# The second attention and the last layer's gate, regrouped over single tiles

**Profiler page.** The page is one execution under the profiler, slowest core; times in us unless marked ns, Lnnn a source line. Parts: engine busy times, 40 slices in busy tenths (PEclk is TensorE's granted clock), DMA queues, the critical chain, the costliest instruction groups (busy, mean ns, idle before and its releaser), DMA issues.

```text
span 1188.7 us, 19411 instructions
## 1 busy us (share of the span) xinstructions
PE 978.4 (82%) x6712; PEld 900.6 (76%) x6713; DVE 748.5 (63%) x1710; ACT 551.0 (46%) x1246; POOL 378.4 (32%) x327
## 2 busy tenths in 40 slices
PE   2769998779998599999999999965645149999993
PEld 2659997669997399999999999964533138898993
DVE  5679886569886657543433443445756848886771
ACT  2548776648775433334444444325533024444440
POOL 3530001530001403734333242264120034554542
PEclk9879999979999799999999999995777559999997
DMA  9700000010000311223322333131042023446421
GB/s 335 244 1 1 1 1 2 1 49 2 1 2 1 96 44 41 103 89 111 110 85 70 110 114 113 38 110 49 10 174 77 0 108 103 114 114 173 123 34 20
DMA packets 44774, 88.32 MB, mean 74 GB/s; under 512 B 7074, under 2 KB 37858, under 8 KB 42402
## 3 DMA queue, kind: packets, MB, share of 16 engines
q0 software_dynamic: 10896, 36.84, 11.0%
q1 hardware_dynamic: 27618, 43.38, 10.8%
q10 hardware_dynamic: 6192, 7.21, 1.8%
HBM read 56.68 MB, written 30.21 MB: 73 GB/s over the span
## 4 chain that ended last, share of the span: by engine, by line
PE 72%; DVE 13%; POOL 4%; ACT 4%; issue 3%; DMA 3%; ACTq 0%; SPq 0%; DVEq 0%; POOLq 0%
PE psum L1800 41%; PE psum L2075 9%; PE psum L2277 7%; PE psum L1913 4%; PE psum L2061 3%; POOL rms L513 2%; DVE reached L1678 2%; PE psum L1894 1%; DVE dup L1149 1%; PE psum L1931 1%; DVE hot L1729 1%; DVE stat L1094 1%; DMA gate_w<-in_gate 1%; PE psum L2037 1%; DVE ssq L1136 1%
## 5 line engine op out<-in xcount | busy, mean ns | idle before, releaser
L1489 DVE TENSOR_TENSOR hT_l<-psum,hT_h 128x384 fp32r<-128x384 f32 x108 | 53.0, 491 | 122.2 <-ACT hT_h L686 121.5
L1800 PE MATMUL psum<-w_h,xbT_h 128*128 128x320 f32 (+1 forms) x304 | 101.9, 335 | 1.2 <-issue 1.0
L545 POOL TENSOR_TENSOR oT_l<-oT,oT_h 128x256 fp32r<-128x256 f32 x32 | 23.3, 728 | 243.4 <-ACT oT_h L686 243.4
L1800 PE MATMUL psum<-w_h,xbT_l 128*128 128x320 f32 (+1 forms) x304 | 98.5, 324 | 0.0
L1800 PE MATMUL psum<-w_l,xbT_h 128*128 128x320 f32 (+1 forms) x304 | 98.1, 323 | 0.0
L2075 PE MATMUL psum<-w_h,hT_h 128*128 128x256 f32 x324 | 93.8, 290 | 1.6 <-DVE hT_l L1489 1.6
L2075 PE MATMUL psum<-w_l,hT_h 128*128 128x256 f32 x324 | 90.9, 280 | 0.0
L1278 DVE TENSOR_TENSOR pT_l<-psum,pT_h 128x512 fp32r<-128x512 f32 x128 | 84.4, 680 | 6.9 <-ACT pT_h L686 6.7
L677 POOL DMA_INDIRECT y<-ye,tokens x32 | 58.3, 1823 | 86.9 <-DVE ye L1787 79.6
L581 POOL TENSOR_TENSOR w_l<-w_raw,w_h 128x4352 fp32r<-128x4352 f32 x8 | 76.9, 9615 | 24.7 <-ACT w_h L686 24.6
L686 ACT ACTIVATE pT_h<-psum 128x512 fp32r<-128x512 f32 x128 | 69.8, 603 | 27.4 <-PE psum L1913 27.4
(11 more groups left out here) (397 smaller groups left out, 3148.6 us busy)
## 6 DMA issues: line engine op xcount, KB each, us to landing
w_raw<-in_experts POOLq DMA_DIRECT2D x8, 2176.0 KB, 8.9
v_raw<-in_experts SPq DMA_DIRECT2D x8, 2048.0 KB, 8.7
expert_rows<-zeros SPq DMA_DIRECT2D x1, 6144.0 KB, 22.5
expert_results<-zeros SPq DMA_DIRECT2D x1, 6144.0 KB, 40.6
xb<-expert_rows SPq DMA_DIRECT2D x39, 128.0 KB, 2.0
expert_results<-y_sb ACTq DMA_DIRECT2D x38, 128.0 KB, 1.7
x<-in_x SPq DMA_DIRECT2D x4, 512.0 KB, 7.9
y<-x POOLq DMA_DIRECT2D x1, 2048.0 KB, 16.5
```

The costliest lines, as they stand in the source:

```text
L1489: dve.tensor_tensor(hT_l[:, 3 * c:3 * c + whole, :], psum[:, 5 + c, 0:whole * P].rearrange("p (k c) -> p k c", k=whole), hT_h[:, 3 * c:3 * ...
L1800: last = pe.matmul(o, l, r, start=n == 0, stop=n == len(pairs) - 1)
```

**Old kernel.**

| | us |
|---|---|
| time, median of 3 runs | 1194.89 (1194.47 to 1195.16) |
| the profiled execution's own time | 1190.36 |
| its span | 1188.7 |
| layer 0's last results are in memory, DVE starts to add them | 795.95 |
| the second attention's last tile is added | 876.24 |
| first pass of the search over the gates | 914.05 |
| POOL starts to gather the first expert's rows | 954.24 |
| the second expert's first-half weights (v_raw) are requested | 958.84 |
| the first expert's rows have landed | 967.60 |

**Computes.**

```python
x = x + _L0_ffn_ref(_layernorm(x), ...)        # a shared expert, and the 2 best of 8 experts for each token
x = x + _L1_xattn_ref(_layernorm(x), ctx_768, Wq, Wk, Wv, Wo, bo)
x = x + _L1_ffn_ref(_layernorm(x), ...)

def _L1_xattn_ref(q, kv, ...):                 # 4 heads
    scores = jnp.einsum('bhqd,bhkd->bhqk', qh, kh) * scale
    attn = jax.nn.softmax(scores, axis=-1)
    ctx = jnp.einsum('bhqk,bhkd->bhqd', attn, vh)
    return ctx @ Wo.T + bo

def _L1_ffn_ref(x, Wg, W1, b1, W2, b2):
    S = jax.nn.sigmoid(xt @ Wg).T              # 8 experts x 2048 tokens
    G, I = jax.lax.top_k(S, k)                 # each expert takes its k = 512 best tokens
    ex = xt[I]
    hid = jax.nn.gelu(jnp.einsum('ekh,ehf->ekf', ex, W1) + b1[:, None, :], approximate=False)
    out = (jnp.einsum('ekf,efh->ekh', hid, W2) + b2[:, None, :]) * G[..., None]
    return jnp.zeros_like(xt).at[I.reshape(-1)].add(out.reshape(-1, h))
```

**Modification.** The attention, the adding and statistics before it, and the norm and gate after it become one loop over single tiles on each engine; i runs from -6 to 25, and each operation acts on the tile i plus or minus an offset. Eight PSUM banks are used in turn by whatever comes next on PE (`banks_in_turn`). Both layers' gate weights are loaded at the start and split in the first layer. The last norm's subtraction and scaling move from DVE to POOL; the inverse standard deviation is taken for each tile instead of each group. All 16 low results are added before the loop, six instead of four buffers hold the high ones. The first 12 of the 16 tiles' gates are spread while the loop runs. The constants of the search are made on POOL before the loop, the candidates' shifts on DVE near its end. The low part of the first expert's first-layer weights moves from DVE, where it followed the token lists, to POOL, ahead of its gathers; the order of the first two lists' flags and outputs is changed, and the rows of layer 1 are stored in four pieces. The diff, cut to its core:

```diff
+RESULTS = 6
+ROWS_AT = TILES // RESULTS * 16
+FIRST, LAST = -6, TILES + 10
+GROUP_ENDS = range(GT - 1, TILES, GT)
...
+def banks_in_turn():
+
+
+    order = []
+    for i in range(FIRST, LAST):
+        order += [(name, i + ahead) for name, ahead in (("weights", 0), ("result", -1), ("scores", 2), ("gate", -4), ("tokens", 3))
+                  if 0 <= i + ahead < TILES]
+        order += [(name, (i + ahead) // GT) for name, ahead in (("columns", -6), ("logits", -5))
+                  if 0 <= i + ahead < TILES and (i + ahead) % GT == GT - 1]
+    uses, held = {}, {}
+    for n, use in enumerate(order):
+        bank = (n - len(order)) % 8
+        uses[use] = bank, held.get(bank)
+        held[bank] = use
+    return uses, held
+
+
+TURNS, HELD = banks_in_turn()
...
+        def got(t):
+            q = t % RESULTS
+            return (s[f"got{q}"], GT * 16) if q < 4 else (s[f"ga{q - 4}"], 0)
+        def bank1(use):
+            return TURNS[use][0]
+        def left(engine, use):
+            if use is None:
+                return
+            name, n = use
+            sem, value = {"tokens": ("x1l", n + 1), "scores": ("e1", (n + 1) * H), "weights": ("p1l", n + 1),
+                          "result": ("x1a", 1 + n + 1), "gate": ("gx_l", TILES + n + 1), "logits": ("lgt", GROUPS + n + 1),
+                          "columns": ("r1_e", n + 1)}[name]
+            engine.wait_ge(s[sem], value)
...
-            sp.wait_ge(s["x1a"], 1 + TILES)
-            sp.dma_start(v_raw[:], ap["experts1"][0]).then_inc(s["v_in"], 16)
-            sp.dma_start(gate1_w[:], ap["gate1"]).then_inc(s["gw_in"], 16)
+            rows1_tiled = rows1.rearrange("(t p) d -> p t d", p=P)
+            for g in range(GROUPS):
+                tiles = slice(g * GT, (g + 1) * GT)
+                if g == GROUPS - 1:
+                    sp.wait_ge(s["x1a"], 1 + TILES)
+                    sp.dma_start(v_raw[:], ap["experts1"][0]).then_inc(s["v_in"], 16)
+                sp.wait_ge(s["xn_s"], TILES + NORM1_DVE + (g + 1) * GT)
+                sp.dma_start(rows1_tiled[:, tiles, 0:D], xn[:, tiles, :]).then_inc(s["row1"], 16)
             sp.dma_start(b1[:], ap["b1"]).then_inc(s["b_in"], 16)
             sp.dma_start(b2[:].rearrange("p e d -> p (e d)"), ap["b2"].partition_broadcast(P)).then_inc(s["b_in"], 16)
-            rows1_tiled = rows1.rearrange("(t p) d -> p t d", p=P)
-            sp.wait_ge(s["xn_s"], 2 * TILES + NORM1_DVE)
-            sp.dma_start(rows1_tiled[:, :, 0:D], xn[:]).then_inc(s["row1"], 16)
             sp.wait_ge(s["r1"], R1_GATES)
             sp.dma_start(rows1_tiled[:, :, D:XG], gates[:]).then_inc(s["row1"], 16)
-            sp.wait_ge(s["row1"], 32)
+            sp.wait_ge(s["row1"], (GROUPS + 1) * 16)
...
+            def inverse_tile(t):
+
+                r = rstd[:, t:t + 1]
+                pool.tensor_scalar(r, mean_var[:, t, 1:2], 1.0, LN_EPS, ALU.mult, ALU.add).then_inc(s["veps"], 1)
+                inverses[0] += 1
+                pool.wait_ge(s["veps"], inverses[0])
+                pool.tensor_tensor(r, r, neg_half[:, 0:1], ALU.pow).then_inc(s["rstd_s"], 1)
+                pool.wait_ge(s["rstd_s"], inverses[0])
+
+            def gathered_high(t):
+
+                if t >= RESULTS:
+                    pool.wait_ge(s["out0"], t - RESULTS + 1)
+                gather_results(y_got[:, t % RESULTS, :], 1, t, got(t)[0])
+
+            def shifted2(t):
+
+                pool.wait_ge(s["aggr_s"], 2 * TILES + t + 1)
+                inverse_tile(t)
+                pool.tensor_scalar(shift[:, t:t + 1], mean_var[:, t, 0:1], rstd[:, t:t + 1], -1.0, ALU.mult, ALU.mult).then_inc(s["sh_s"], 1)
+
+            def normalized3(t):
+
+                pool.wait_ge(s["aggr3_s"], t + 1)
+                inverse_tile(t)
+                pool.tensor_scalar(xn[:, t, :], x[:, t, :], mean_var[:, t, 0:1], rstd[:, t:t + 1],
+                                   ALU.subtract, ALU.mult).then_inc(s["xn_s"], 1)
+
+            for i in range(FIRST, LAST):
+                if 0 <= i - 5 < TILES:
+                    normalized3(i - 5)
+                if 0 <= i + 6 < TILES:
+                    gathered_high(i + 6)
+                if 0 <= i + 3 < TILES:
+                    shifted2(i + 3)
+
+            pool.wait_ge(s["x1a"], 1 + TILES)
+            pool.iota(columns_b[:], pattern=[[1, P]], base=1, channel_multiplier=0,
+                      allow_small_or_imprecise_dtypes=True).then_inc(s["k1c"], 1)
+            pool.dma_start(out_tiled, x[:]).then_inc(s["sadd"], 16)
+
+
+            for c in range(CUTS):
+                cols = slice(c * CUT, (c + 1) * CUT)
+                pool.wait_ge(s["vs_hs"], c + 1)
+                pool.tensor_tensor(v_l[0][:, cols], v_raw[:, cols], v_h[0][:, cols].bitcast(F32), ALU.subtract).then_inc(s["vs_ls"], 1)
...
-            for t in range(3):
-                tokens_high(t)
-            exponentials1(0)
-            for t in range(TILES):
-                if t + 1 < TILES:
-                    exponentials1(t + 1)
-                attention_high(t)
-                if t + GT < TILES:
-                    normalized2(t + GT)
-                if t + 3 < TILES:
-                    tokens_high(t + 3)
-
-
-            gate_logits(1, gate1_w, gate1_h, x2T_h, 2 * GT, logit1T, gates)
-
-            act.wait_ge(s["lgc"], 2)
-            act.activation(gates[:], gates[:], ACT.Exp, scale=-1.0).then_inc(s["r1_e"], 1)
+                copy(p1T_h[:, t % GT], chunks(bank1(("weights", t))), "p1h")
+
+            def gate_high(t):
+
+                cols = slice(t % (2 * GT) * P, (t % (2 * GT) + 1) * P)
+                act.wait_ge(s["tp0"], TILES + t + 1)
+                if t >= 2 * GT:
+                    act.wait_ge(s["lg_s"], GROUPS + t // GT - 1)
+                copy(x2T_h[:, :, cols], chunks(bank1(("gate", t))), "gx_h")
+
+            def logits_out(g):
+
+                act.wait_ge(s["lg_s"], GROUPS + g + 1)
+                copy(logit1T[:, g % 2, :], psum[0:E, bank1(("logits", g)), :], "lgt")
+
+            def gate_exponentials(g):
+
+                act.wait_ge(s["lg_t"], 1 + g + 1)
+                act.activation(gates[:, g * GT:(g + 1) * GT].rearrange("p t e -> p (t e)"), psum[:, bank1(("columns", g)), 0:GT * E],
+                               ACT.Exp, scale=-1.0).then_inc(s["r1_e"], 1)
+
+            def gates_spread(t, n, sem):
+
+                copy(spread[:, t:t + n], gates[:, t:t + n].unsqueeze(3).broadcast_to((P, n, E, LANES)), sem)
+
+            for i in range(FIRST, LAST):
+                if 0 <= i + 1 < TILES:
+                    exponentials1(i + 1)
+                if i - 6 in GROUP_ENDS:
+                    logits_out((i - 6) // GT)
+                if i - 7 in GROUP_ENDS:
+                    gate_exponentials((i - 7) // GT)
+                if i - 9 in GROUP_ENDS[:-1]:
+                    g = (i - 9) // GT
+                    act.wait_ge(s["r1"], 2 * (g + 1))
+                    gates_spread(g * GT, GT, "spr_a")
+                if 0 <= i + 3 < TILES:
+                    normalized2(i + 3)
+                if 0 <= i < TILES:
+                    attention_high(i)
+                if 0 <= i - 4 < TILES:
+                    gate_high(i - 4)
+                if 0 <= i + 3 < TILES:
+                    tokens_high(i + 3)
             act.wait_ge(s["r1"], R1_GATES)
-            for g in (1, 3):
-                copy(spread[:, g * GT:(g + 1) * GT], gates[:, g * GT:(g + 1) * GT].unsqueeze(3).broadcast_to((P, GT, E, LANES)), "spr_a")
+            gates_spread(TILES - GT, 2, "spr_a")
...
             blocks_done(dve)
-            dve.wait_ge(s["got_low"], TILES * 16)
-            for t in range(2 * GT):
+            for t in range(TILES):
+                if t % GT == 0:
+                    dve.wait_ge(s[f"got{t // GT}"], GT * 16)
                 combine_low(t)
...
+            for i in range(FIRST, LAST):
+                if 0 <= i + 4 < TILES:
+                    mean_variance(2, i + 4)
+                if 0 <= i + 5 < TILES:
+                    combine_high(i + 5)
+                if 0 <= i - 2 < TILES:
+                    sums3(i - 2)
+                if 0 <= i + 1 < TILES:
+                    reciprocals1(i + 1)
+                if 0 <= i + 5 < TILES:
+                    sums2(i + 5)
+                if i - 8 in GROUP_ENDS:
+                    if i - 8 == TILES - 1:
+                        candidates()
+                    one_more((i - 8) // GT)
+                if 0 <= i - 2 < TILES:
+                    mean_variance(3, i - 2)
+                if 0 <= i + 1 < TILES:
+                    shares1(i + 1)
+                if 0 <= i + 2 < TILES:
+                    maxima1(i + 2)
+                if i - 8 in GROUP_ENDS:
+                    gates_out((i - 8) // GT)
+                if 0 <= i < TILES:
+                    attention_low(i)
+                if 0 <= i - 1 < TILES:
+                    added1(i - 1)
+                if 0 <= i + 3 < TILES:
```

(169 more changed lines are left out.)

119 lines of the change are left out of this document (46 added, 73 removed).

**After the run.** Run time went down by 2.5%.

| | before | after |
|---|---|---|
| time, median | 1194.68 us (4 runs) | 1161.61 us (4 runs, 1158.63 to 1164.78) |
| ratio | | 0.9753, 95% interval 0.9728 to 0.9779 |
| span of the profiled execution | 1188.7 | 1160.3 |

The ratio is worth 29.5 us of the time before; it is not the quotient of the two medians, which would be 0.9723, and the two profiled spans differ by 28.4 us. It is simplest to set the two profiles side by side from the moment when DVE adds layer 0's first expert result (795.95 us before, 795.57 after); ahead of it the change only adds the load and the split of the last layer's gate weights. All columns but the last are time since that moment. The last is the rest of the span.

What follows compares the result with a forecast made beforehand. No engine was taken to bound it, only waits between engines busy about two thirds of the time. 104 us for 118.1 (14 less), 2.25 for the lists and 4.5 for the gather: 21 us less, 1174 us, between 1163 and 1187.

Steps and rivals of the forecast that it cites:

- Sixteen steps, 72 us: New loop: sixteen steps, 4.8 us for those that have everything and 4.2 for the first and last, 72 us together.
- ACT at 3.9 us and DVE at 4.3: Full step of the new loop: ACT's exponentials and four more operations about 3.9 us, DVE's operations about 4.3 us.
- POOL's new work was not on the path: Work moved to POOL by the change: claimed not to be on the path; no time was given for it.
- The 16 low results: Ahead of the loop's steps: 16 low results on DVE at about 0.5 us each, 8.4 us.
- the filling of the pipeline: Start of the new loop: filling the pipeline was to take 12 us.
- from the end of the last add to the search: Last added tile through its norm, gate, spread and transposes: 12 us.
- The gate weights' load leaves the path: Between the attention's end and the search: the change takes the gate weights' load, 10.8 of 37.8 us, off the path.
- the lists' order: After the search: gathering for the first expert starts when its own list is done, one flags operation of 2.25 us earlier.
- the gather's last part: First expert's gather, last part 7.58 us: lands some 4.5 us sooner, as the second expert's weight load falls into the search.
- the low weights' move would cost nothing: First low parts made on POOL: not on the path, and the second expert's load falls where nothing needs the DMA engines.
- The other side's case: New loop: each step over 6.5 us, four engines waiting in fixed order, PE at lower clock; 27 us more, 1201 us; slower 0.05.

**Why the direction was right and the sizes were off.**

The forecast was 1174 us, 21 us less, with a range of 1163 to 1187. The median came out at 1161.61 us, just below the range; by the ratio to the kernel before it is 29.5 us less, which from 1194.89 would be 1165.4 us. The main cause of the gain: the last norm and gate, which stood as a stage of 38.2 us behind the attention, now run under it and leave 14.8 us, at no cost to the attention's end (79.3 us behind the first add, for 79.9), because the attention's new form had shortened it enough to pay for them (what is new in it: single tiles, all low results first, six gather buffers). With the norm and gate moved behind the single-tile attention again, the attention ended at 62.2 us, but the search began 13.3 us later than in after. Behind the start of the search the profiles have another 4.1 us: the search 3.7 longer, the first expert's rows 6.8 sooner behind it, the rest 1.0 shorter.

How the 24.0 us up to the search divide, by the runs: 13.3 us are the overlap. The other 10.7 us remain when the gate is moved behind. The early load of the gate weights alone, in the kernel before, gave 6.0 us. In that order the new form shortened the attention by 17.7 us, and 13 us of that came back, most likely by the norm on POOL at 2.24 us a tile: behind the attention stood 45.2 us, where the kernel before with its gate weights loaded early had 32.5. Which part of the new form shortened the attention was not isolated. The eight banks in turn are ruled out, in the order without the gate among it: with two for each use the attention took 61.5 us. The wait for a group of four tiles' statistics and inverse stood twice in the chain before; the first time:

```profile
834.25 1.42 DVE stat L1094 x4
835.69 0.39 DVE mean_var L1097 x4
836.44 1.05 POOL rstd L495
```

Around each of the two waits, two successive tiles were added 4.6 and 5.6 us apart, elsewhere in the group 3.0 us; with the norm and gate moved behind the single-tile attention it was 2.6 us nearly throughout. By these spacings the two waits are some 8 of the 17.7 us, an estimate that no run isolates. The granted clock is a second candidate: 0.80 in the attention before, 0.91 and then 1.00 in the two halves of the attention without the gate among it. PE's pieces fill 24.5 us of the chain before between 815 and 877 us; if they alone had shrunk with the clock, that would be about 4 us, again an estimate, and it overlaps with the first, as the clock may have risen because the waits were gone.

Point by point:

- "Sixteen steps, 72 us" is the term that failed. From the first weights' transpose (818.26) to the end of the last tile's add (875.3) it was 57.0 us. I gave every step 4.2 to 4.8 us, as if nearly all held nearly everything. But the loop has 32 steps, into which each tile's parts are spread, and only a few steps hold all of them: the attention's results were added every 2.9 to 3.2 us at first, every 4.6 to 5.2 us in the middle and every 1.2 to 3.9 us at the end.
- The engine was wrong too. I summed ACT at 3.9 us and DVE at 4.3 and said that POOL's new work was not on the path. POOL's full step is 5.02 us, its normalization alone 1.24 us where DVE had taken 0.40, and POOL fills the chain from 823 to 880.8. With one more operation of about 0.6 us for each of 16 tiles the search began 9.7 us later. That the total came out better than forecast, although the engine that set the pace was slower than the one I summed, is because so few steps are full; in that it is partly luck.
- The 16 low results were 8.3 us (said: 8.4), the filling of the pipeline behind them 14.4 (12), and from the end of the last add to the search 14.4 (12). Together with the steps 94.1 us, where I had 104.
- "The gate weights' load leaves the path" was right, but its 10.8 us in the chain were worth 6.0 when the load alone was taken out, since POOL's constants and inverses ran under it.
- From the first list's flags to the first expert's rows I had 2.25 us for the lists' order and 4.5 for the gather's last part; measured are 6.8 in all, and that the sum fits is luck. The last part landed 4.8 us sooner (7.58 to 2.81), so that term was right. The order of the lists gave 0.5 instead of 2.25, because the gather that starts early runs beside DVE's second flags operation and takes 1.99 us, where it takes 1.11 with DVE idle. The remaining 1.5 I had not counted: with DVE's low weights gone from beside them, POOL's first two gathers take 1.11 and 1.01 us (in the kernel with the lists in the old order), where the kernel before has 2.06 and 1.80. With the low weights back on DVE the whole stretch took 19.4 us for 12.3.
- That the low weights' move would cost nothing was wrong: while POOL makes them, two DVE operations of the search's first round take 1.80 and 2.26 us instead of 0.16. With them on DVE the search lasted 34.6 us, with them on POOL 38.3. By the two profiles the move is still worth 3.1 us net.
- The other side's case, over 6.5 us a step with PE at its lower clock, did not come: the granted clock in the loop was 0.91, up from 0.80 in the attention's stretch before. Its sum was also off: sixteen steps of 6.5 us are 104 us, 32 more than my 72 and not 27, so it should have said 1206 us.

**What to carry to other kernels.**

In a pipeline over tiles, write down for each engine what each step holds, with the first and last ones as they are, and sum the steps; neither the fullest step times their number nor the engine with the most instructions gives the time. Take a load's share of the chain of waits as the most that moving it can be worth, until it is seen what ran under it (here 6.0 us of 10.8). When work goes to POOL, look at what DVE does at that moment: here two operations of one element with both inputs in SBUF took 1.80 and 2.26 us beside POOL's subtractions of 2.33 us, and POOL's gathers took 1.8 to 2.3 us instead of 1.0 beside DVE's operations of that form.

**What the runs showed that I had not expected.**

- A DVE operation of one element per partition took 2.26 us while POOL subtracted 128x1024 pieces of 2.33 us, and 0.16 us without; those that read PSUM did not change.
- POOL's share of an indirect gather is 1.0 us while DVE is idle, and 1.8 to 2.3 us while DVE runs operations with two SBUF inputs (the first expert's four gathers in the kernel with the low weights on DVE: 2.31, 1.78, 1.95, then 1.00 once DVE had finished at 932.5). By the page "SBUF — State Buffer" of the Trainium skill, section "Who interferes with whom", it is DVE's second SBUF input that meets a GpSimd instruction reading SBUF; these durations fit that, though no run here changed the inputs alone. The same section has tensor_tensor on DVE as not stalling a DMA that POOL issues; for these indirect gathers the measured 1.8 to 2.3 us decide, and they did get longer.
- POOL's power on 128x1 takes 0.56 us and on 128x4 1.04 us, so four single tiles cost 2.2 us where a group cost 1.04. Its subtract-and-scale of 128x256 takes 1.24 us, DVE's took 0.40 in the kernel before.
